# Moving the low halves of the second expert weights, a residual sum and the late conditioner chunks of a two-layer kernel

**Profile.** The page is one execution under the profiler, slowest core; times in us unless marked ns, Lnnn a source line. Parts: engine busy times, 40 slices in busy tenths (PEclk is TensorE's granted clock), DMA queues, the critical chain, the costliest instruction groups (busy, mean ns, idle before and its releaser), DMA issues. The chain is left out here.

```text
span 968.4 us, 11749 instructions
## 1 busy us (share of the span) xinstructions
PE 825.2 (85%) x3842; PEld 397.1 (41%) x3842; DVE 774.4 (80%) x1246; ACT 559.4 (58%) x880; POOL 545.2 (56%) x467
## 2 busy tenths in 40 slices
PE   3236687787798999999999999999859979979998
PEld 2113343333343444444444444454324434534443
DVE  7996899998999899899888898886873677687321
ACT  5565556746677565666655666465543826657221
POOL 4447776676666566566566666573642633824411
PEclk9999799899899999999999999999989989989999
DMA  6122322222241361322422233211664012000011
GB/s 207 33 108 55 87 77 55 76 65 67 69 106 33 71 188 36 66 55 66 131 65 55 65 90 75 55 34 23 142 194 131 1 44 87 0 35 10 1 44 43
DMA packets 111764, 68.94 MB, mean 71 GB/s; under 512 B 86980, under 2 KB 92120, under 8 KB 111064
## 3 DMA queue, kind: packets, MB, share of 16 engines
q1 hardware_dynamic: 105896, 62.95, 24.5%
q10 hardware_dynamic: 5808, 5.25, 1.8%
HBM read 38.82 MB, written 8.39 MB: 49 GB/s over the span
## 5 line engine op out<-in xcount | busy, mean ns | idle before, releaser
L591 POOL TENSOR_TENSOR qp<-qp,scale 128x512 f32<-128x512 f32 x128 | 134.3, 1049 | 180.4 <-DVE qp L1092 178.8
L585 POOL TENSOR_TENSOR qp<-src,rinv 128x512 f32<-128x512 f32 x128 | 151.0, 1180 | 81.1 <-DVE rinv L1123 79.1
L1321 PE MATMUL ps_gate<-wg,yT 128*128 128x512 f16 x768 | 189.5, 400 | 2.5 <-ACT silu L768 2.5
L1321 PE MATMUL ps_o<-wd,hx 128*128 128x512 f16 x768 | 178.6, 383 | 8.6 <-DMA hx<-split 8.6
L1321 PE MATMUL ps_up<-wu,yT 128*128 128x512 f16 x768 | 178.5, 383 | 8.2 <-DVE src L1099 8.2
L759 ACT ACTIVATE ps_o<-qp 128x512 f32<-128x512 f32 x128 | 76.8, 600 | 114.2 <-DVE qp L1092 112.3
L676 ACT ACT_TABLE_LOAD x95 | 121.9, 1283 | 15.5 <-PE ps_gate L1321 11.6
L1321 PEld LDWEIGHTS ps_gate<-wg,yT 128*128 128x128 f16 x768 | 78.5, 103 | 96.2 <-issue 16.5
L1321 PEld LDWEIGHTS ps_up<-wu,yT 128*128 128x128 f16 x768 | 75.3, 99 | 98.9 <-DVE src L1099 11.1
L1321 PEld LDWEIGHTS ps_o<-wd,hx 128*128 128x128 f16 x768 | 75.4, 99 | 98.1 <-DMA hx<-split 9.3
L596 POOL TENSOR_TENSOR split<-qp,split 128x512 f16<-128x512 f32 x80 | 101.8, 1273 | 10.5 <-ACT split L752 10.3
(11 more groups left out here) (220 smaller groups left out, 1241.6 us busy)
## 6 DMA issues: line engine op xcount, KB each, us to landing
f_nat<-in_fside_BxSxS_dram SPq DMA_DIRECT2D x5, 1024.0 KB, 6.2
src<-in_L_ffn_gate_w_dram SPq DMA_DIRECT2D x16, 256.0 KB, 2.7
x_nat<-in_x_dram SPq DMA_DIRECT2D x4, 1024.0 KB, 9.0
x_res<-in_x_dram SPq DMA_DIRECT2D x16, 256.0 KB, 2.7
src<-in_L_ffn_up_w_dram SPq DMA_DIRECT2D x16, 256.0 KB, 2.6
src<-in_L_ffn_down_w_dram SPq DMA_DIRECT2D x16, 256.0 KB, 3.1
x_dram<-x_res SPq DMA_DIRECT2D x16, 256.0 KB, 2.8
x_nat<-x_dram SPq DMA_DIRECT2D x3, 1024.0 KB, 5.1
```

The source lines that it names most:

```text
L585: nc.gpsimd.tensor_tensor(blocks(qp[:, u % 4, :]), blocks(src[:, u % 4, :]), spread(rinv[:, u % 4, :]), ALU.mult).then_inc(s_qp, 1)
L591: nc.gpsimd.tensor_tensor(at, at, spread(scale[:, u % 4, :]), ALU.mult).then_inc(s_deq, 1)
L1321: ins = t.matmul(bank_, lhs(a, k), rhs(c, k), start=first and k == 0 and n == 0, stop=last and k == nk - 1 and n == 2)
```

**Old kernel.**

| what | value |
|---|---|
| time, median of 3 runs | 970.61 us |
| time of the profiled execution | 970.38 us |
| span in its profile | 968.4 us |
| TensorE busy in the span | 825.2 us (85%) |
| VectorE | 774.4 us (80%) |
| ScalarE | 559.4 us (58%) |
| GpSimd | 545.2 us (56%) |
| mean granted TensorE clock | 0.961 |

**Reference program.**

```python
# conditioner: k = v = f, r = x; ekv = exp(min(k, 30)) * v
a = a * decay + ekv_t          # forwards and backwards; the same for exp(k)
out = sigmoid(r) * (num / max(den, 1e-8)) * (0.8 + 0.2 * tf)
# layer 0, feed-forward (q = blockwise fp8 rounding, blocks of 32)
h = silu(q(y) @ q(gate_w).T) * (q(y) @ q(up_w).T)
x = x + q(h) @ q(down_w).T
# layer 1, experts (combine: 8 weights per row, all but two are zero)
for e in range(8):
    out = out + combine[:, e, None] * (y @ Wa[e] @ Wb[e])
x = x + out
```

**Modification.** Only `Wa` and the raw loads up to part 5 stay in layer 0. The parts 4 to 7 of `Wb` are split in expert steps 0, 1, 3 and 5, the loads of parts 6 and 7 go to the queue of SP, and `second` of batch 0 waits for the part that it needs. The last residual sum stands behind the first `expert`. The first `first` is issued two units earlier. The late chunks begin in every second step.

```diff
 def late_conditioner_steps():
     lags = {"f": 0, "a1": 1, "a2": 1, "a3": 2, "ln": 2, "b": 3}
-    begins = (0, 2, 4, 7, 10, 12, 14, 16)
+    begins = (0, 2, 4, 6, 8, 10, 12, 14)
...
-    SPLITS = {LASTS + 13 + n: (2 * n, 2 * n + 1) for n in range(4)}
+    SPLITS = {LASTS + 13 + n: (2 * n, 2 * n + 1) for n in range(2)}
+    SECOND_SPLITS = {0: 4, 1: 5, 3: 6, 5: 7}
...
+            for part in (6, 7):                          # SP, behind the units
+                sp.wait_ge(s_wlo, part - 1)
+                sp.dma_start(raw[part % 2]..., moe_b_v[...]).then_inc(s_raw[part % 2], 16)
             sp.wait_ge(s_lgt, 1)
...
                 if g in LATE["f"] or g in LATE["ln"] or (following and e == AT_ROUTER):
                     tables(LOG_EXP)
+                if g in SECOND_SPLITS:                   # ScalarE, expert step g
+                    split_high(SECOND_SPLITS[g])
                 if g in LATE["f"]:
...
                 expert(b, e)                             # VectorE, expert step g
+                if g == 0:
+                    sum_x1(len(GROUPS) - 1)
...
                     cond_min(j * KC + c, c)
+                if g in SECOND_SPLITS:
+                    split_low(SECOND_SPLITS[g])
                 if following and e == AT_ROUTER:
...
-                if u in SUMS:                            # VectorE, units
+                if u in SUMS and SUMS[u] + 1 < len(GROUPS):
                     sum_x1(SUMS[u])
...
             def second(b, e, tiles=range(NT)):           # TensorE
                 pe.wait_ge(s_mlo, b * NE + (e + 1))
+                if b == 0:
+                    pe.wait_ge(s_wlo, 5 + e // 2)
...
-                if u == LASTS + 18:
+                if u == LASTS + 16:
                     pe.wait_ge(s_wlo, 4)
                     pe.wait_ge(s_ylo, KC)
                     first(0, 0)
...
-            pe.wait_ge(s_wlo, 8)
             pe.wait_ge(s_nq, NU)
```

More of the change, by code:

```diff
@@ L537, in _ @@
                     load_rows(0)
+            for part in (6, 7):
+                sp.wait_ge(s_wlo, part - 1)
+                sp.dma_start(raw[part % 2].rearrange("p (e c) -> p e c", e=2), moe_b_v[:, 2 * (part % 4):2 * (part % 4) + 2, :])\
+                    .then_inc(s_raw[part % 2], 16)
             sp.wait_ge(s_lgt, 1)
```

**Forecast.** Bound by the VectorE, ScalarE, GpSimd and DMA relay in the passage, and by the slowest relay or TensorE in expert steps. 6.5 us saved less 4.5, plus chunk gains, made 3.5 us: 967.1 us, range 961.5 to 971.5.

**Outcome.** Run time stayed within half a per cent, down by 0.47%.

The changed kernel takes 967.58 us (median of 9 runs, 966.37 to 968.40), the kernel before in the same sessions 971.24 us. The ratio is 0.9953, with a 95% interval of 0.9937 to 0.9969: about 4.6 us less. (The medians lie only 3.7 us apart; the means, 971.97 and 967.45 us, lie 4.5 apart, since two of the nine executions of the kernel before took about 975.5 us.) The profiled execution spans 965.8 us against 968.4.

The account below looks back on a forecast made before the run.

Parts of the forecast that it names:

- The passage ends 6.5 us sooner without the halves: Passage from feed-forward to expert steps: without two pairs of low halves on VectorE, last down product ends 6.5 us earlier.
- The halves give 4.5 us back: Expert steps: four returned parts cost about 2.6 us in steps 0 and 1, 0.6 in step 3, 1.3 in step 5.
- So 2.0 us stay: Passage and early expert steps together: of the 6.5 us saved, 4.5 come back, leaving a gain of 2.0 us.
- The dense chunks bring 1.5 us: Later expert steps: about 1 us gained in step 7, steps 8 to 11 even, about 0.5 us in steps 16 to 19.
- The sum: Whole kernel: a gain of 3.5 us, 2.0 staying from passage and early steps, the rest from the denser chunks; 967.1 us.
- 1 us on the early product: Steps 0 and 1: the early first multiply gives back 1 us, already counted in their loss of about 2.6 us.
- The strongest way to the other side: Halves delay early steps about 2.5 us each, TensorE's clock falls, steps 8 to 11 lose 2 us: 973 us; slower 0.23.

**Why the prediction was right in its time and wrong in where it came from.**

In what follows, the gain at a step is how much sooner VectorE begins that expert step than in the kernel before, both taken from a common row of the two traces just ahead of the change; each kernel was profiled in one execution.

**The main cause.** The edit that makes the kernel faster is the first expert product, issued two units earlier. Before, it ran for 3.22 us between the last down products, where TensorE was the bound, behind a wait of 7.02 us in which it could have run. This edit alone made the kernel before about 3.0 us faster (ratio 0.9969, 0.9951 to 0.9987; medians 968.47 against 971.88 us); the last down product ended 2.83 us sooner, and 2.87 us were left at the last expert step. The changed kernel without this edit and without the late residual sum is as slow as before (ratio 0.9995, 0.9979 to 1.0012), so by this pair of kernels the two edits are worth about 4 of the 4.6 us. The late sum adds nothing that the times show: early product and late sum together have a ratio of 0.9968 (0.9957 to 0.9979), though their trace shows 4.1 us at the last step, where the first weighting no longer stands behind the last down product.

**By which way the changed kernel comes by its gain is not shown.** In its trace 0.94 us are gained at step 6 and 0.60 at step 16; 3.2 come in steps 16 to 19, where the dense chunks (late conditioner chunks that begin in every second step) alone gave 3.4. Without the early product and the late sum the gains are 0.15 us at step 6, -3.04 at step 16 and 0.30 at the last step, where the changed kernel has 3.82. So only 0.8 of the 3.5 us between these two kernels arise up to step 6, near the two edits; 2.9 arise in steps 8 to 15, which take 65.7 us in the changed kernel (granted clock 0.92) and 68.3 to 68.6 in the other three kernels with dense chunks (0.90). One of these three, with the moved halves shrunk to 8 of 1024 columns, has both edits too, so they do not by themselves keep the clock up; one profile of each kernel can't tell whether the changed kernel keeps it up in every execution.

**The passage ends 6.5 us sooner without the halves: right in size, wrong in what it is worth.** The passage is the stretch up to the end of the last down product. It ended 5.98 us sooner. The forecast credited this to the low halves moved out of it, and let the early product fill a part of the gap, worth 1 us in step 0. Each edit shortens the passage by itself: the early product by 2.83 us, the moved halves with the product in its old place by 6.18. They don't add up, and of the two only what the product brings, with the halves in their old place, costs nothing later.

**The halves give 4.5 us back: nearly right.** The expert steps 0 to 5, four of which now make a part of the halves, took 5.0 us back (a gain of 5.98 at the last residual sum, 0.94 at step 6). Steps 0 and 1 took 2.1 (said: 2.6), steps 3 and 4 1.7 (said: 0.6), step 5 1.1 (said: 1.3). Step 3 was mis-sized: ScalarE makes its half ahead of the starting values for VectorE's backward scans, which then waited 2.94 us instead of 1.99, on top of VectorE's own half. With the early product and the late sum undone, the stretch from the last sum to step 6 grew by 6.03 us: the halves cost in the steps what they saved in the passage. With the halves shrunk to 8 of 1024 columns the changed kernel reached step 6 5.6 us sooner, but took only some 2 us less (ratio to before 0.9933, 0.9917 to 0.9949, against 0.9953 for the whole change; the intervals overlap).

**So 2.0 us stay, of which the halves were to be the source: this step failed.** Moving the halves is worth nothing that these runs could measure: with the product early, the sum late and the chunks in their old steps, the kernel has a ratio of 0.9968 with the halves in their old place and of 0.9970 with them moved (0.9957 to 0.9979 and 0.9954 to 0.9985). In the traces of these two kernels the moved halves cost 3.2 us up to step 16 (a gain of 0.88 us with them, 4.07 without); 2.5 of these came back in steps 16 to 20, 1.7 of them in step 20, where in this one execution the matmuls behind the routing product took 2.75 us (granted clock 1.00) instead of 4.43.

**The dense chunks bring 1.5 us: not shown.** The forecast was 1 us in step 7, nothing in steps 8 to 11 and 0.5 us in steps 16 to 19. Alone they gave a ratio of 0.9993 (0.9978 to 1.0008). The gain in step 7 came (1.5 us in steps 6 and 7), and steps 16 to 19 gave 3.4; but steps 8 to 11, said to come out even, took 2.5 us more, and steps 12 to 15 another 2.1. In the changed kernel they took 1.3 and 0.5 more. A part of the difference is the clock. With the chunks alone, twelve matmuls of step 6 took 5.30 us and those of step 10, behind a wait of 2.18 us for ScalarE, 4.45; in the changed kernel they took 4.33 and, behind a wait of 1.76 us, 2.76.

**The sum.** That the forecast of 967.1 us met 967.58 is luck. It put 2.0 us on the moved halves, which are worth nothing that was measured, and 1 us on the early product, which brings 3.0 by itself; and 1.5 us on the chunks, which alone left 0.3 us in the trace and a ratio that can't be told from 1. Whether the halves and the dense chunks together add anything to the early product and the late sum stays open: 0.9953 for the whole change lies below 0.9968, but the intervals (0.9937 to 0.9969, 0.9957 to 0.9979) overlap, and a kernel with the early product, the late sum and the dense chunks, but the halves in their old place, was not run.

**The strongest way to the other side** named the low clock in gaps that the halves open, and 2 us lost in steps 8 to 11. Both took place: the second product of step 0 waited 2.96 us, and its matmuls then took 4.44 us instead of 2.75; steps 8 to 11 lost 1.3 us, and 2.5 with the chunks alone. The clock cost less than feared: as the trace reads, VectorE came to the weightings of steps 1 to 6 without a wait for TensorE.

**What to carry to other kernels.**

Where an engine waits and then runs several products in a row, look first for one among them whose inputs were ready before the wait: moved into the wait alone, it cost nothing elsewhere here (2.83 us gained, 2.87 left at the last step), while the work that was moved from one bound stage to another was paid for again there (6.18 us saved, 6.03 given back). When several edits come together, a time that fits the forecast says nothing on which of them made it; run the smallest one alone, and the whole without it. Even then the traces must say where the gain lies: what an edit brings alone need not be what it brings beside the others. Lay two traces side by side from a common row close to the change, as earlier stretches differ by more (here 5.1 us) than the change brings.

**What the runs showed of the hardware.**

TensorE ran at two speeds: 24 back-to-back matmuls of 128x512 took 5.35 us and twelve 2.75 (granted clock 1.00, 2.4 GHz), and in the slow stretches twelve took 5.30 (0.50, 1.2 GHz). Groups of twelve in between, such as 4.44 us (0.61), hold stretches at both. The Trainium skill states in "TensorE: Matmul & The Clock Gate", section "Wait — 56ns, not 53.3ns?", that at 512 columns matmuls follow each other by 215.7 ns at 2.4 GHz and by 426.7 ns at 1.2 GHz. This agrees with the trace: between the starts at 710.94 and 713.53 us of the changed kernel lie twelve matmuls (216 ns each), between 719.62 and 724.86 us twelve slow ones (437 ns each, 2% above the page's figure).

I had not expected the clock to fall where TensorE did not stand idle. The 32 routing matmuls of 128x9 in step 20 of the changed kernel kept TensorE busy for 3.63 us at a granted clock of 1.00, without a wait behind them, and the next twelve took 4.44 us (0.60). The same twelve took 4.38 to 4.44 us in six of the seven other kernels, but 2.75 us (1.00) in the kernel with all but the dense chunks, behind the same rows; what decides between the two was not found.

Nor did a shorter wait help by itself: ahead of the third last down product it fell from 7.02 to 3.02 us, and the slow product behind it still took 5.30 us.
